# Matmuls that nobody reads, at the head of attention and ahead of two output layers of a feed-forward

### What is the reference?

```python
x = x + conv_ref(_ln_c(x), qkv_w, qkv_b, proj_w, proj_b, rel_height, rel_width)
t = _to_tokens(x)
t = t + ffn_ref(_ln_t(t), W1, b1, W2, b2)
x = _from_tokens(t, x)

# conv_ref, per window and head
qs = qs * SCALE
attn = jnp.einsum('bqd,bkd->bqk', qs, ks) + rel_pos_emb(qs, rel_height, rel_width)
attn = jax.nn.softmax(attn, axis=-1)
out = jnp.einsum('bqk,bkd->bqd', attn, vs)
out = jnp.einsum('oc,bchw->bohw', proj_w, out) + proj_b[None, :, None, None]

# ffn_ref: q_mul rounds to 5+2 bits, q_acc to 5+10 bits
h = jax.nn.relu(q_acc(q_acc(q_mul(t) @ q_mul(W1).T) + q_mul(b1)))
y = q_acc(q_acc(q_mul(h) @ q_mul(W2).T) + q_mul(b2))
```

### What was edited?

A helper issues n matmuls of 128 fp32 columns (the identity against the 96-column `center`) into a PSUM bank that nobody reads in between. Three stand behind the first part of the first scores of a strip, two behind the scores of groups 0 and 1 (for group 0 behind the transpose of the maxima), and three ahead of the output layers of chunks 1 and 2 of the feed-forward. That is 13 matmuls a strip. Nothing else is altered, and no wait is added.

```diff
+            def keep_busy(bank, n):
+                for _ in range(n):
+                    mm(ps[0:C, bank, 0:128], center[:, :], ident[:, :], start=True, stop=True)
+
...
                     if q < QUADS:
                         scores(i, q, 0)
+                        if q == 0:
+                            keep_busy(O_BANK[0], 3)
                         scores(i, q, 1)
                         if q == 0:
                             pe.wait_ge(ln_xn, nth(i + 1, NL, NL))
                             transpose_maxima(i, 1)
+                        if q < LAG:
+                            keep_busy(O_BANK[0], 2)
...
                     if 0 <= t - 3 < NQ - 1:
+                        if t >= 4:
+                            keep_busy(F_XC[0], 3)
                         ffn_output(i, t - 3)
```

### Where does the old version spend its time?

One profiled execution on the slowest core, in us unless ns is written; L12 is line 12 of the kernel. 1 busy time (PEld: TensorE's weight loads), 2 busy tenths in 40 slices (PEclk: granted clock), 3 DMA queues, 4 the chain that ended last, 5 costly groups with the idle time before them and its releaser, 6 DMA issues.

```text
span 6658.3 us, 237073 instructions
## 1 busy us (share of the span) xinstructions
PE 5808.9 (87%) x93708; PEld 3673.4 (55%) x93708; DVE 5201.5 (78%) x8749; ACT 4032.2 (61%) x6382; POOL 2271.4 (34%) x1995
## 2 busy tenths in 40 slices
PE   5898888888888888888888888888888888888887
PEld 3555555655555555555555565565555555655555
DVE  5787787787778877878778778777787787787877
ACT  3566666666665665666656656666566666565665
POOL 1233243342332333423323334233233342342333
PEclk8999999989999999999999998998999999999998
DMA  4434434434344344343443443434434434344342
GB/s 79 78 73 80 75 73 83 73 76 80 72 81 77 72 80 75 74 84 68 81 76 74 79 76 73 86 68 80 78 73 79 76 71 86 68 80 79 72 79 50
DMA packets 358573, 505.63 MB, mean 76 GB/s; under 512 B 93864, under 2 KB 270585, under 8 KB 351650
## 3 DMA queue, kind: packets, MB, share of 16 engines
q1 hardware_dynamic: 357794, 492.95, 40.8%
HBM read 133.62 MB, written 50.33 MB: 28 GB/s over the span
## 4 chain that ended last, share of the span: by engine, by line
PE 41%; issue 21%; DVE 16%; POOL 10%; ACT 7%; DMA 3%; SPq 1%; DVEq 1%; POOLq 0%; ACTq 0%
PE ps L350 15%; POOL x_lo L1109 5%; PE ps L612 5%; PE ps L530 4%; DVE arena L998 4%; PE ps L562 4%; DVE arena L954 4%; PE ps L632 3%; DVE mx L975 3%; PE ps L556 3%; DMA q_stack<-nm 2%; POOL z L1125 2%; POOL y_sb L1129 2%; DVE r L1058 2%; PE ps L597 2%
## 5 line engine op out<-in xcount | busy, mean ns | idle before, releaser
L975 DVE TENSOR_REDUCE mx<-ps 128x3 f32<-128x432 f32 x2048 | 1159.0, 601 | 330.3 <-PE ps L485 314.5
L1125 POOL TENSOR_TENSOR z<-y,bq 96x512 f16<-96x512 f16 x256 | 287.0, 1121 | 3187.7 <-ACT y L883 3178.7
L1117 POOL TENSOR_TENSOR arena<-arena 128x448 f16<-128x448 f32 (+1 forms) x1024 | 1208.2, 1203 | 357.8 <-ACT arena L832 356.7
L832 ACT ACTIVATE arena<-ps 128x1152 f32<-128x1152 f32 (+1 forms) x1024 | 941.3, 968 | 555.2 <-PE ps L530 546.9
L998 DVE TENSOR_TENSOR arena<-arena 128x704 f16<-128x704 f32 (+1 forms) x1024 | 1127.9, 1142 | 185.0 <-ACT arena L832 181.9
L805 ACT CAST arena<-ps 96x512 f16<-96x512 f32 (+2 forms) x1216 | 725.7, 602 | 899.8 <-PE ps L350 867.0
L954 DVE TENSOR_TENSOR arena<-ps,arena 96x512 f16<-96x512 f32 (+2 forms) x1216 | 782.9, 669 | 404.5 <-ACT arena L805 404.5
L485 PEld LDWEIGHTS ps<-k_stack,q_stack 106*64 106x64 f16 x12288 | 427.6, 113 | 932.9 <-DVE mx L975 619.8
L562 PE MATMUL ps<-v_main,arena 128*64 128x33 f16 x24576 | 670.3, 188 | 112.1 <-issue 111.2
L530 PE MATMUL ps<-q_stack,k_stack 128*128 128x64 f16 x12288 | 561.3, 209 | 229.7 <-DMA q_stack<-nm 104.8
L485 PE MATMUL ps<-k_stack,q_stack 106*64 106x144 f16 x12288 | 703.2, 239 | 59.8 <-DVE mx L975 27.7
(11 more groups left out here) (117 smaller groups left out, 11628.0 us busy)
## 6 DMA issues: line engine op xcount, KB each, us to landing
q_stack<-arena SPq DMA_DIRECT2D x1920, 64.0 KB, 2.3
k_stack<-arena SPq DMA_DIRECT2D x1152, 99.0 KB, 4.2
x_in<-in_x_strips SPq DMA_DIRECT2D x390, 192.0 KB, 2.4
x_res<-in_x_queries SPq DMA_DIRECT2D x64, 768.0 KB, 5.8
y_strips<-y_sb SPq DMA_DIRECT2D x256, 192.0 KB, 2.2
q_stack<-arena SPq DMA_DIRECT2D x768, 48.0 KB
v_left<-v_tmp SPq DMA_DIRECT2D x512, 51.0 KB, 2.0
x_in<-in_x_strips SPq DMA_DIRECT2D x65, 36.0 KB, 1.7
```

The source lines that it names most:

```text
L832: activation(p32[q % NPS][:, cols].rearrange("p (b n) -> p b n", b=len(banks)), ps[:, banks[0]:banks[0] + len(banks), 0:H * 64], ACT.Exp). ...
L975: nc.vector.tensor_reduce(mx[g][:, 0:H * MP[g]].rearrange("p (g b h j) -> p g b h j", b=2, h=3, j=jg) [:, k // jg, half, :, k % jg], ps[:, ...
L1117: tt(p_lo[q % NPS][:, cols], p32[q % NPS][:, cols], hi[:, cols], ALU.subtract)\
```

### What were the times without the change?

| | |
|---|---|
| median of 3 runs | 6666.6 us |
| profiled execution | 6660.08 us, span 6658.3 us |
| TensorE matmuls busy | 5808.9 us (87%), 93708 instructions |
| VectorE busy | 5201.5 us (78%) |
| ScalarE busy | 4032.2 us (61%) |
| GpSimd busy | 2271.4 us (34%) |
| mean granted TensorE clock | 0.929 of full speed |

### What did the forecast say?

TensorE or VectorE was taken to set most of a strip of about 103 us. Gains of 1.5 and 0.4 us made 1.9 us a strip, 120 us in 63, cut to 80 us: 6586 us, range 6530 to 6660 us.

### Faster or slower?

Change in run time: +3.1%.

The changed kernel takes 6867.59 us (median of 4 runs, 6864.31 to 6892.32) where the kernel before took 6666.99 us: a ratio of 1.0309, 95% interval 1.0285 to 1.0333. It is 3.1% slower, 201 us, or 3.2 us in each of the 63 turns of the loop. The profiled execution has a span of 6863.6 us, and yet the mean granted TensorE clock rose from 0.929 to 0.966.

What follows compares the result with a forecast made beforehand.

Steps and rivals of the forecast that it cites:

- the forecast's own way to the other side: TensorE's clock falls anyway, a little later; thirteen half-speed matmuls, about 0.5 us a strip unhidden, make 6700 us; slower overall: 0.10.
- the clock's two falls a strip: TensorE's granted clock halves in the first third of attention and at the feed-forward's end, both after idle gaps.
- matmuls in the gaps would keep it up: Fillers in two feed-forward gaps (1.40, 1.65 us) and two at attention's head hold the clock, though not in every strip.
- the forecast gain of 80 us: Whole kernel: 1.9 us a strip, 120 us in 63 strips, of which two thirds were taken.
- the first term: End of the feed-forward: full speed until the last output layer, which then waits for h8; up to 1.5 us a strip.
- the second: Attention: scores behind the 1.71 us wait about 0.6 us faster, counted as 0.4 us because VectorE paces soon after.
- Its price is small: Added matmuls on TensorE: 0.2 to 0.25 us each, three fitting each feed-forward gap and two the 1.71 us wait.
- nothing useful moves back by more than a few tenths: Work behind the added matmuls is delayed by at most a few tenths of a us, and that ahead of other waits.

### Why was the prediction wrong?

**The main cause.** The change was forecast to save 80 us and cost 201 us, because it made TensorE's loop body longer than the twelve code blocks that it had just filled. The body grew from 3063 to 3115 instructions, and a block of 16384 bytes holds some 256, so the branch that closes a turn moved from the end of the twelfth block to 43 instructions into a thirteenth. There it waits for the code of the loop's head: the branch took 0.361 us before and 3.618 us after, 199 us more summed over the trace. The unchanged kernel, with its loop head merely moved so that its branch lay at the same place, went from 6675.72 to 6847.14 us with no matmul added. The changed kernel with all its matmuls, and its branch 243 instructions into a block, took 6634.69 us with a branch of 0.361 us.

**What does the waiting.** The jump finds its target only if the block was asked for early enough. With the branch 43, 71 and 243 instructions into its block, the changed kernel's branch took 3.5 to 3.6, 1.23 and 0.36 us. Without the prefetch hint, an instruction at the top of the turn, it took 3.678 us even 243 instructions in, and the kernel 6836.3 us. The Trainium skill, in "Runtime: NRT & Kernel Launch", section "Instruction fetch mechanics", says that code is refilled in 16 KiB blocks and that a taken branch whose target is not held forces a fetch before execution goes on; the packets of 16384 bytes and the branch of 3.6 us agree with it. The request itself is not in the trace, but the fetches fit one that is made on entry into the last block. In the median turn that block was entered 1.2, 3.1 and 12.3 us ahead of the branch, and the last packet of code was fetched 1.0 us into the branch, 1.5 us ahead of it and 8.4 us ahead of it. A long branch ended some 2.5 us behind the start of that packet.

**The clock still falls at the seam.** While TensorE stood in the branch its granted clock went down, and the head of attention, which the added matmuls were to protect, ran at half speed. This was the forecast's own way to the other side (the clock falls all the same, for 6700 us), and it came about here, but it was not the main cost. Busy time by stretch in the changed kernel, with the granted clock third from the end:

```profile
3519.50:3521.00 1.50, 0.64 (x8) 0.37 (x8) 1.50 (x4) 1.47 (x5) 0.48 (x2) 1.00 0.00 0
3521.00:3523.50 2.50, 0.00 (x0) 0.00 (x0) 0.97 (x3) 0.81 (x3) 2.14 (x3) 0.60 0.02 7
3523.50:3525.00 1.50, 1.05 (x19) 1.06 (x20) 0.00 (x0) 0.00 (x0) 0.00 (x0) 0.50 0.05 11
3525.00:3528.00 3.00, 3.00 (x42) 2.76 (x41) 0.89 (x1) 1.84 (x3) 1.64 (x1) 0.50 0.00 0
```

The mean clock of 0.966 means some 467 us at half speed (2 x 0.034 x 6863.6). With the branch short it was 0.993, some 93 us; before the change 0.929, some 945 us. The Trainium skill, "TensorE: Matmul & The Clock Gate", Part 1, has activity release the throttle and idleness bring it back; these rows agree. The low clock at the head of attention cost little here: from the first scores to those of group 2 it was 6.76 us a turn with the long branch, at a mean clock of 0.66, and 6.84 us with the short one, at 0.99, where TensorE waited longer instead. The two changed kernels lie 245 us apart on the same chip (6880.09 and 6634.69 us), or 4.3 us a turn. Of these 2.9 us lie between the branch and the first scores, and 1.4 us between the scores of group 4 and those of group 7, at a mean clock of 0.97 and 1.00. There TensorE waits for GpSimd's low halves only in the kernel with the long branch (24.8 us in all); what makes that stretch longer was not tested.

**The steps that held.** That the clock's two falls a strip follow idle gaps, and that matmuls in the gaps would keep it up, was right: the output layer that took 1.48 us took 0.82 us, at a granted clock of 1.00. At the head of attention the clock stayed up only where the branch was short (0.99 against 0.66).

**Why 80 us came out with the loops placed alike.** With both loops starting at the same place of a code block, instruction 200, the kernel took 6714.36 us without the matmuls and 6634.69 us with them. That this is the forecast gain of 80 us is luck. The forecast counted 1.5 us a turn at the end of the feed-forward and 0.4 us in attention, and took two thirds of the sum. Between these two kernels' traces, the stretch from the last hidden layer to the last output layer became 0.4 us shorter (6.29 to 5.86 us) and attention 0.9 us: the first term was over three times too large and the second under half of what came. In attention 1.6 us were gained between the scores of group 2 and those of group 4, of which 0.7 us is lost again around them. Against the kernel before at its own place (6675.72 us) the gain is 41 us, half of the forecast.

**A term that was too large.** Up to 1.5 us a strip was forecast at the end of the feed-forward, on the ground that the last output layer would wait for a tile already done at its old time. From the last hidden layer to that output layer it was 6.82 us before (3389.17 to 3395.99) and 6.00 us after (3390.22 to 3396.22), so 0.8 us came back; over all turns the mean went from 6.35 to 5.91 us, and 0.4 us came back. In the strip shown VectorE, which makes the tile, became the limit: its cast of h8 started at 3394.50 us and took 1.62 us where it had taken 0.96 us.

```profile
3394.50 1.62 DVE L1075 CAST h<-r 128x1536 fp8e5<-128x1536 f16 x1
```

**The step that failed.** "Its price is small" counted only the time of the matmuls on TensorE, estimated at 0.2 to 0.25 us each, and "nothing useful moves back by more than a few tenths" followed from it. The first scores of a turn moved back by 2.9 us, and the kernel was 201 us slower. What was put at nothing is the code: 13 matmuls in fp32 are 52 instructions, in a loop whose code is streamed each turn. The estimate for their time was low as well: the 832 of them were busy for 315.8 us, 0.38 us each, and 0.30 us each where the clock stayed up (253.1 us). The page before showed that code is streamed: 769 packets on the instruction queue are 12.0 a strip. That the twelfth block was full but for 9 instructions shows only in the count of 3063.

### What carries over to other kernels?

When a loop's code is streamed each turn, count its instructions against the code blocks before adding any: read the packets of the instruction queue per turn and the duration of the closing branch. A branch a few dozen instructions into a fresh block may wait microseconds for its target; moving the loop's head, which adds no work to a turn, gave 3.6% back here (6880 to 6635 us). The same move cost the kernel before 39 us (6676 to 6714 us), as its branch had nothing to gain: read the branch first. Time two versions of a kernel with their loops placed alike, or the difference that is read may be that of the code's place.

### What did the runs show of the hardware?

- The same kernel, with only its loop's head moved in the code, varied between 6675.72, 6714.36 and 6847.14 us (slots near 0, 200 and 52), and the changed one between 6634.69, 6697.74 and 6880.09 us (slots 200, 28 and 0; slot 28 on another chip).
- Where the closing branch had to wait for code, it ended some 2.5 us behind the start of the last code packet, in each of five kernels.
- In attention, where TensorE's instructions are small, code packets followed each other every 3.8 us in the median in the kernel before, and all 183 waits of over 0.15 us without a releaser inside a turn, the feed-forward's output layers left out, stood 3 to 16 instructions into a block. That these are waits for code is the plain reading; no run tested it.
- A prefetch hint at the top of a turn did not ensure the code at its end: with it the branch still took 3.6 us when it lay 43 instructions into a block.
- Half speed cost less than its length suggests: with both heads at slot 200, the matmuls took the half-speed time from some 926 us (clock 0.931, span 6711.9 us) to some 93 us (0.993, 6619.8 us), and that saved 80 us, the time of the added matmuls included.
